# Attention stage: the pair sums, x plus them and residual plus shift move from GpSimd to VectorE; GpSimd issues its gathers in one run

## The chip, the cores and the metric

One core of a Trainium2 chip runs the whole program. The metric is the device time of one execution in microseconds (us). TensorE (PE in the rows), VectorE (DVE), ScalarE (ACT), GpSimd (POOL) and SyncE (SP, which issues most DMAs) each work through a queue of their own, strictly in order, and meet at semaphores.

## The reference

The program is a graph transformer of four sublayers over 8 graphs of 1024 nodes with 128 features. The change lies in the third, a multi-head attention over the graph's adjacency, and in what it takes over from the second, a mixture of experts whose output is `x + shared + routed`; a row's two routed parts lie somewhere in a table in memory.

```
x = x + shared(x) + routed(x)                      # the end of sublayer 2
xn = layernorm(x)
X, q, k = heads(lrelu(xn @ W_lin + b_lin)), heads(lrelu(xn @ W_q)), heads(lrelu(xn @ W_k))   # 4 heads
att = sigmoid(q k^T * scale)
adj_h = adj * att
deg = sum(adj_h, -1);  dis = where(deg > 0, deg ** -0.5, 0)
Y = (dis_row * adj_h * dis_col) @ X
x = x + layernorm(Y) * ln_g + ln_b                 # sublayer 3
```

## The kernel before

**The stage.** `attention_gnn_stage` (lines 1108 to 1592) runs a pipeline over graphs: iteration `i` (0 to 9) of every engine's outer loop holds 16 steps `n`, two halves of the queries by eight tiles of keys. In a step TensorE makes the scores of four heads (L1317, into the single PSUM tile `S`), ScalarE takes their sigmoid (L1420, into `AH`), VectorE multiplies by the adjacency (L1450, `multiply`, 128x2048 elements), and TensorE sums the products two steps later into degrees (`degrees`, L1344) and eighteen steps later multiplies them with X (`products`, L1330). So iteration `i` holds the scores of graph `i`, most products of graph `i - 1` and the output of graph `i - 2`.

**Side work.** At most steps TensorE has one more product for a neighbouring graph (`SIDE`, lines 1070 and 1071): transposes of degrees, outputs and inputs, and the projections k, q and X. All go into one PSUM tile `M`; `side` waits until the one before has been read (`side_free`). Degrees of the first half are transposed at step 10 (`deg0`), VectorE reads them there (`read_degrees`, L1493 and L1494), and TensorE's next side product is `q0` at step 11.

**The inputs.** x of a graph is what sublayer 2 left in memory plus two gathered rows per node. GpSimd gathers (L1242): 16 indirect DMAs a graph, 8 tiles for each of the tables `Gt[0]` and `Gt[1]`. `gather(i, part)` waits until x of graph `i - 1` is ready (`x_ready`), since both tables are used again. Then `Gt[0] += Gt[1]` and `X += Gt[0]`. For graphs 1 and 2 VectorE does both (`DVE_SUMS = 3`, `stats_x`, L1456 and L1458), in iterations 0 and 1 at steps 3 and 4 (`STATS_AT`). For graphs 3 to 7 GpSimd does them (`combine`, L1251 and L1254), after the last gather, at the end of iteration `i - 2`; VectorE then takes the statistics of x at step 0 of the next iteration (`stats_x`, L1460).

**The output.** `finish` (L1525, step 13) multiplies the normalized Y and adds R, the residual, to which GpSimd has added `shift` (ln_b) at L1288; R is loaded at step 2.

**GpSimd's order in an iteration** is written out by hand (lines 1264 to 1299): four gathers, the power for x's norm (`norm_in.power`, L136), the power of the second half's degrees (`root`, L1234), four gathers, the addition to R, four gathers, the power for Y's norm, the power of the first half's degrees, four gathers, `combine`. VectorE's order is that of lines 1551 to 1592.

Of the kernel before, what the change touches and what calls it, by code (L numbers as in the profile page):

```python
# [1073 lines left out]
def is_graph(i):  # L1074
    return 0 <= i < B
# [32 lines left out]
def attention_gnn_stage(nc, x_in, ys, slots, kept, X, W, Gt, xnT, Wc, YT, dis_last, x_out, adjT, b_lin, ln_g, ln_b, W_x, b_xT, W_sliceT, b_slice,  # L1108
# [6 lines left out]
    with ExitStack() as ctx:  # L1115
# [109 lines left out]
        def _(pool):  # L1225
# [3 lines left out]
            pool.wait_ge(consts, 1)  # L1229
            wide = lambda a: a[:, :].unsqueeze(1).to_broadcast([P, T, D])  # L1230

# [5 lines left out]
            def gather(i, part):  # L1237
                if is_graph(i):
                    wait(pool, x_ready, i - 1)
                    for m in part:  # L1240
                        k, t = divmod(m, T)
                        pool.indirect_dma_start(  # L1242
                            Gt[k][:, t, :], None, ys,
                            bass.IndirectOffsetOnAxis(ap=slots[:, k, T * i + t:T * i + t + 1], axis=0),
                            bounds_check=limit).then_inc(gathered, 16)

            def combine(i):
                if i < DVE_SUMS:
                    return
                pool.wait_ge(gathered, 256 * i + 256)  # L1250
                pool.tensor_tensor(Gt[0][:, :, :], Gt[0][:, :, :], Gt[1][:, :, :], ALU.add).then_inc(pair_ready, 1)  # L1251
                pool.wait_ge(pair_ready, i - DVE_SUMS + 1)
                pool.wait_ge(x_loaded, 16 * i)
                pool.tensor_tensor(X[:, :, :], X[:, :, :], Gt[0][:, :, :], ALU.add).then_inc(x_ready, 1)  # L1254

            gather(1, range(SECOND, 16))
            combine(1)
            gather(2, range(2))
# [3 lines left out]
            gather(2, range(10, 16))  # L1262
            combine(2)
            for i in range(1, B + 2):
# [17 lines left out]
                if i > 1 and is_graph(i - 1):  # L1282
                    root(i - 1, 1)
                gather(i + 2, range(4, 8))
                if is_graph(i - 2) and i - 2 < B - 1:
                    pool.wait_ge(w_loaded, 48)
                    pool.wait_ge(r_loaded, 16 * (i - 1))
                    pool.tensor_tensor(R[:, :, :], R[:, :, :], wide(shift), ALU.add).then_inc(shifted, 1)  # L1288
                gather(i + 2, range(8, 12))
                if is_graph(i - 2) and i - 2 < B - 1:  # L1290
# [4 lines left out]
                if is_graph(i):  # L1295
                    root(i, 0)
                gather(i + 2, range(12, 16))
                if is_graph(i + 2):
                    combine(i + 2)

# [141 lines left out]
        def _(dve):  # L1442
# [3 lines left out]
            def multiply(g):  # L1446
# [4 lines left out]
                                  ALU.mult).then_inc(ah_dve, 1)  # L1451

            def stats_x(i):
                if i < DVE_SUMS:
                    dve.wait_ge(gathered, 256 * i + 256)
                    chain.link(dve.tensor_tensor(Gt[0][:, :, :], Gt[0][:, :, :], Gt[1][:, :, :], ALU.add))  # L1456
                    dve.wait_ge(x_loaded, 16 * i)
                    dve.tensor_tensor(X[:, :, :], X[:, :, :], Gt[0][:, :, :], ALU.add).then_inc(x_ready, 1)  # L1458
                if i < B:
                    dve.wait_ge(x_ready, i)  # L1460
                else:
                    dve.wait_ge(x_loaded, 16 * B)
                norm_in.stats(dve, X, i - 1, (i - 1) % 2)
# [87 lines left out]
            for i in range(B + 2):  # L1551
                for n in range(STEPS):
# [26 lines left out]
                    if n == 12 and i + 1 == B:  # L1579
                        read_fold()  # L1580
                    if n == 8 and is_graph(i - 2) and i - 2 < B - 1:
                        stats_y(i - 2)
# [8 lines left out]
                    if n == 15 and is_graph(i):  # L1591
                        scale_X(i, 0)


# [911 lines left out]
```

## Time and profile before

| | us |
|---|---|
| runs shown, median of 3 | 1518.17 (1517.6 to 1520.04) |
| profiled execution, its own time | 1518.51 |
| its span | 1516.8 |
| attention stage, from TensorE's first scores to the next stage's first product | 667.2 to 1187.1 of the span |
| whole span, busy: TensorE, VectorE, ScalarE, GpSimd | 1400.9, 1014.1, 748.0, 695.2 |

A row of a timeline gives the start in us from the span's start, the time of the instruction (or of several alike that follow one another, `x8`), its engine, its line, what it writes and reads, the shape, and in brackets how long the engine was idle before it and who ended that. TensorE's four heads run side by side, so a step's scores, degrees or products stand as one row of 8 records. A row of a stretch gives each engine's busy time and, as PEclk, TensorE's granted clock as a share of full speed.

### The profile page before, as it was taken

Reading aid. Unit: us, or ns where it says so; the run is one execution under the profiler, and the core shown is the slowest. Engines: PE = TensorE matmul, PEld = TensorE weight load, DVE = VectorE, ACT = ScalarE, POOL = GpSimd, SP = SyncE. Lnnn points to the kernel's source line nnn. Section 1 sums busy time; section 2 is a strip of 40 time slices with the busy share of each in tenths; the row PEclk is TensorE's granted clock in tenths of the full one; section 3 lists DMA queues with packets and bytes.
Section 4 is the critical chain, followed back from the end, with each engine's and each line's share of the span. In section 5 each row is a group of like instructions: output and inputs, shape, how many; then the busy total and the mean of one; then the engine's idle time right before and its main releaser. Section 6 shows DMA issues by size and latency. Waiting matters only on the chain. (4 is left out here: it accounts for less than half of the span.)

```text
span 1516.8 us, 25067 instructions
## 1 busy us (share of the span) xinstructions
PE 1400.9 (92%) x9010; PEld 811.6 (54%) x9010; DVE 1014.1 (67%) x2212; ACT 748.0 (49%) x1184; POOL 695.2 (46%) x500
## 2 busy tenths in 40 slices
PE   4999999899999999988898999999999879999998
PEld 1455455669999999642222222222222457773488
DVE  2467776533333333259869999999998699967732
ACT  2465655634444444345565555655554467872110
POOL 1117776750000000567588879776124588971000
PEclk9999999999999999999999999999999999999999
DMA  9747737276778775544334433433332221004024
GB/s 294 268 167 276 265 120 232 87 194 191 228 228 233 233 231 180 167 136 126 94 94 127 140 104 119 122 120 113 91 92 63 93 72 43 15 1 91 1 88 138
DMA packets 207600, 215.26 MB, mean 142 GB/s; under 512 B 23270, under 2 KB 164710, under 8 KB 207477
## 3 DMA queue, kind: packets, MB, share of 16 engines
q1 hardware_dynamic: 199284, 196.81, 42.7%
q0 software_dynamic: 8192, 16.86, 3.6%
q8 instruction: 72, 1.18, 0.3%
q14 instruction: 52, 0.42, 0.1%
HBM read 168.54 MB, written 45.07 MB: 141 GB/s over the span
## 5 line engine op out<-in xcount | busy, mean ns | idle before, releaser
L1420 ACT ACTIVATE c_AH<-c_S 128x2048 f32<-128x2048 f32 x128 | 240.6, 1879 | 217.4 <-PE c_S L1317 217.4
L1450 DVE TENSOR_TENSOR c_AH<-c_AH,c_A 128x2048 f32<-128x2048 f32 x128 | 310.5, 2432 | 28.2 <-ACT c_AH L1420 20.9
L810 ACT ACTIVATE a_A<-a_DG,a_A 128x256 f32<-128x256 f32 (+1 forms) x192 | 93.8, 527 | 208.2 <-PE a_DG L677 206.9
L1242 POOL DMA_INDIRECT G<-ys,slots x102 | 167.6, 1644 | 46.4 <-issue 26.9
L530 POOL DMA_INDIRECT rows<-a_S,a_slots x128 | 134.1, 1047 | 50.0 <-issue 38.1
L1344 PE MATMUL c_DG<-c_AH,c_ones 128*32 128x512 f32 x1024 | 137.3, 608 | 16.6 <-DVE c_AH L1450 16.6
L557 POOL DMA_INDIRECT a_A<-ys,slots x16 | 16.4, 1024 | 292.6 <-DMA ys<-a_A 288.1
L1330 PE MATMUL c_YA<-c_AH,c_XT 128*32 128x512 f32 x1024 | 134.0, 604 | 8.8 <-DVE c_XT L1503 8.8
L1317 PE MATMUL c_S<-c_Q,c_K 32*128 32x512 f32 x928 | 132.9, 642 | 8.0 <-ACT c_AH L1420 3.6
L648 PE MATMUL a_AG<-a_A,x 128*128 128x512 f32 x256 | 114.1, 599 | 5.1 <-DVE a_Z L891 5.1
L677 PE MATMUL a_DG<-a_A 128*128 128x256 f32 (+1 forms) x336 | 99.9, 420 | 7.0 <-ACT a_A L810 6.0
L690 PE MATMUL a_AG<-a_A 128*128 128x128 f32 x848 | 103.0, 277 | 0.0
L690 PEld LDWEIGHTS a_AG<-a_A 128*128 128x128 f32 x848 | 100.0, 194 | 3.5 <-issue 3.4
L690 PE MATMUL a_TP<-a_A 128*128 128x128 f32 x800 | 96.3, 275 | 0.0
L690 PEld LDWEIGHTS a_TP<-a_A 128*128 128x128 f32 x800 | 93.2, 192 | 2.9 <-issue 2.9
L1317 PEld LDWEIGHTS c_S<-c_Q,c_K 32*128 32x128 f32 x928 | 36.7, 184 | 107.8 <-ACT c_AH L1420 51.1
L677 PE MATMUL a_FG<-a_A 128*128 128x256 f32 (+1 forms) x312 | 86.0, 398 | 0.0
L648 PEld LDWEIGHTS a_AG<-a_A,x 128*128 128x128 f32 x256 | 47.3, 190 | 69.5 <-issue 59.4
L1344 PEld LDWEIGHTS c_DG<-c_AH,c_ones 128*32 128x32 f32 x1024 | 20.3, 108 | 116.1 <-issue 79.4
L985 DVE COPY a_A<-a_AG 128x256 f32<-128x256 f32 x71 | 30.2, 425 | 74.8 <-PE a_AG L658 74.8
L1700 POOL TENSOR_TENSOR s_SW<-s_SW,s_top 128x512 f32<-128x512 f32 x64 | 66.8, 1045 | 24.5 <-DVE s_top L1886 24.0
L810 ACT ACTIVATE a_A<-a_FG,a_A 128x256 f32<-128x256 f32 (+1 forms) x156 | 73.9, 494 | 2.4 <-PE a_FG L677 2.4
(393 smaller groups left out, 2573.7 us busy)
## 6 DMA issues: line engine op xcount, KB each, us to landing
a_A<-in_dram SPq DMA_DIRECT2D x72, 578.0 KB, 4.0
a_A<-in_dram SPq DMA_DIRECT2D x32, 1024.0 KB, 9.5
c_A<-in_dram SPq DMA_DIRECT2D x128, 256.0 KB, 2.8
a_A<-rows SPq DMA_DIRECT2D x71, 129.0 KB, 3.3
ys<-a_A SPq DMA_DIRECT2D x71, 128.0 KB, 2.4
a_X<-in_dram SPq DMA_DIRECT2D x8, 512.0 KB, 12.7
a_R<-in_dram SPq DMA_DIRECT2D x8, 512.0 KB, 5.0
stream<-a_R SPq DMA_DIRECT2D x8, 512.0 KB, 10.0
```

Of the source, the lines that this page charges most:

```text
L530: pool.indirect_dma_start(rows, bass.IndirectOffsetOnAxis(ap=slots[:, k, T * i + t:T * i + t + 1], axis=0), S[i % 3][k][:, t, :], None, bo ...
L648: mm = pe.matmul(AG[:, half(h)], F[:, t, :], adj(i)[:, t, half(h)], start=(t == 0), stop=(t == T - 1))
L677: pe.matmul(up_bank(g, f)[:, 0:n], w_of(g)[:, f * P:(f + 1) * P], xT_of(g)[:, 0:n], start=True, stop=True).then_inc(up_psum, 1)
L690: mm = pe.matmul(YB[g % 2][:, t, :], hT[g % 2][:, f, t * P:(t + 1) * P], w_of(g)[:, F_N + FT + f * D:F_N + FT + (f + 1) * D], start=(f == ...
L810: act.activation(hT[g % 2][:, f, 0:size(g)], up_bank(g, f)[:, 0:size(g)], ACT.Gelu, bias=w_of(g)[:, F_N + f:F_N + f + 1]).then_inc(h_ready, 1)
L1242: pool.indirect_dma_start(Gt[k][:, t, :], None, ys, bass.IndirectOffsetOnAxis(ap=slots[:, k, T * i + t:T * i + t + 1], axis=0), bounds_che ...
L1317: mm = pe.matmul(S[:, h, :], keys[rows, t * P:(t + 1) * P], queries[rows, :], start=True, stop=True)
L1330: mm = pe.matmul(YA[h * HD:(h + 1) * HD, half, :], XT[:, t, h * HD:(h + 1) * HD], ah[:, h, :], start=(t == 0), stop=(t == T - 1))
L1344: mm = pe.matmul(DG[h * HD:(h + 1) * HD, :], ones[:, :], ah[:, h, :], start=(t == 0), stop=(t == T - 1))
L1420: act.activation(AH[g % UNITS][:, :, :], S[:, :, :], ACT.Sigmoid, scale=HD ** -0.5).then_inc(att_ready, 1)
L1450: dve.tensor_tensor(ah[:, :, :], ah[:, :, :], A[g % ADJ_BUFS][:, :].unsqueeze(1).to_broadcast([P, HEADS, HALF]), ALU.mult).then_inc(ah_dve, 1)
L1700: pool.tensor_tensor(SW[k][:, :, :], SW[k][:, :, :], top[n % 3][:, :].unsqueeze(2).to_broadcast([P, SH, G_N]), ALU.subtract).then_inc(cent ...
```

## The change

The sums of gathered rows, x plus that sum, and R plus `shift` are made by VectorE for all graphs: `add_pair(i + 2)` after the multiply of step 9 of iteration `i`, `add_x(i + 2)` after step 15's scaling, `shift_R(i - 2)` after the multiply of step 5. `combine` goes. GpSimd's last twelve gathers of a graph follow one another, after the power of the second half's degrees; in iteration 1 all but the first do, in two pieces around a power. The waits are those of the data: `add_pair` waits for all 16 gathers of its graph.

```diff
--- before.py
+++ after.py
@@ -1227,7 +1227,6 @@
             pool.memset(power[:, :], -0.5).then_inc(consts, 1)
             pool.memset(ones[:, :], 1.0).then_inc(consts, 1)
             pool.wait_ge(consts, 1)
-            wide = lambda a: a[:, :].unsqueeze(1).to_broadcast([P, T, D])
 
             def root(i, half):
                 pool.wait_ge(deg_ready, 2 * i + half + 1)
@@ -1244,23 +1243,12 @@
                             bass.IndirectOffsetOnAxis(ap=slots[:, k, T * i + t:T * i + t + 1], axis=0),
                             bounds_check=limit).then_inc(gathered, 16)
 
-            def combine(i):
-                if i < DVE_SUMS:
-                    return
-                pool.wait_ge(gathered, 256 * i + 256)
-                pool.tensor_tensor(Gt[0][:, :, :], Gt[0][:, :, :], Gt[1][:, :, :], ALU.add).then_inc(pair_ready, 1)
-                pool.wait_ge(pair_ready, i - DVE_SUMS + 1)
-                pool.wait_ge(x_loaded, 16 * i)
-                pool.tensor_tensor(X[:, :, :], X[:, :, :], Gt[0][:, :, :], ALU.add).then_inc(x_ready, 1)
-
             gather(1, range(SECOND, 16))
-            combine(1)
             gather(2, range(2))
             norm_in.power(pool, power, 0, 0)
             gather(2, range(2, 10))
             root(0, 0)
             gather(2, range(10, 16))
-            combine(2)
             for i in range(1, B + 2):
                 if i == 1:
                     root(0, 1)
@@ -1281,12 +1269,7 @@
                     pool.wait_ge(fold_consts, 4)
                 if i > 1 and is_graph(i - 1):
                     root(i - 1, 1)
-                gather(i + 2, range(4, 8))
-                if is_graph(i - 2) and i - 2 < B - 1:
-                    pool.wait_ge(w_loaded, 48)
-                    pool.wait_ge(r_loaded, 16 * (i - 1))
-                    pool.tensor_tensor(R[:, :, :], R[:, :, :], wide(shift), ALU.add).then_inc(shifted, 1)
-                gather(i + 2, range(8, 12))
+                gather(i + 2, range(4, 16))
                 if is_graph(i - 2) and i - 2 < B - 1:
                     norm_y.power(pool, power, i - 2, i % 2)
                 if i == B - 1:
@@ -1294,9 +1277,6 @@
                     pool.tensor_tensor(temp[:, :], temp[:, :], minus[:, :], ALU.pow).then_inc(temp_ready, 1)
                 if is_graph(i):
                     root(i, 0)
-                gather(i + 2, range(12, 16))
-                if is_graph(i + 2):
-                    combine(i + 2)
 
         @block.tensor
         def _(pe):
@@ -1450,12 +1430,23 @@
                 dve.tensor_tensor(ah[:, :, :], ah[:, :, :], A[g % ADJ_BUFS][:, :].unsqueeze(1).to_broadcast([P, HEADS, HALF]),
                                   ALU.mult).then_inc(ah_dve, 1)
 
+            def add_pair(i):
+                dve.wait_ge(gathered, 256 * i + 256)
+                dve.tensor_tensor(Gt[0][:, :, :], Gt[0][:, :, :], Gt[1][:, :, :], ALU.add).then_inc(pair_ready, 1)
+
+            def add_x(i):
+                dve.wait_ge(pair_ready, i)
+                dve.wait_ge(x_loaded, 16 * i)
+                dve.tensor_tensor(X[:, :, :], X[:, :, :], Gt[0][:, :, :], ALU.add).then_inc(x_ready, 1)
+
+            def shift_R(i):
+                dve.wait_ge(r_loaded, 16 * i + 16)
+                dve.tensor_tensor(R[:, :, :], R[:, :, :], shift[:, :].unsqueeze(1).to_broadcast([P, T, D]), ALU.add).then_inc(shifted, 1)
+
             def stats_x(i):
                 if i < DVE_SUMS:
-                    dve.wait_ge(gathered, 256 * i + 256)
-                    chain.link(dve.tensor_tensor(Gt[0][:, :, :], Gt[0][:, :, :], Gt[1][:, :, :], ALU.add))
-                    dve.wait_ge(x_loaded, 16 * i)
-                    dve.tensor_tensor(X[:, :, :], X[:, :, :], Gt[0][:, :, :], ALU.add).then_inc(x_ready, 1)
+                    add_pair(i)
+                    add_x(i)
                 if i < B:
                     dve.wait_ge(x_ready, i)
                 else:
@@ -1578,6 +1569,10 @@
                         fold_weights()
                     if n == 12 and i + 1 == B:
                         read_fold()
+                    if n == 5 and is_graph(i - 2) and i - 2 < B - 1:
+                        shift_R(i - 2)
+                    if n == 9 and DVE_SUMS <= i + 2 < B:
+                        add_pair(i + 2)
                     if n == 8 and is_graph(i - 2) and i - 2 < B - 1:
                         stats_y(i - 2)
                     if n in (10, 11) and is_graph(i - 2) and i - 2 < B - 1:
@@ -1590,6 +1585,8 @@
                         leak_qk(K, i + 1, "k0")
                     if n == 15 and is_graph(i):
                         scale_X(i, 0)
+                    if n == 15 and DVE_SUMS <= i + 2 < B:
+                        add_x(i + 2)
 
 
 KT = INNER // P
```

How the order moves, at three places. First VectorE in iteration 1, steps 6 to 11 (`c_XR` is X before scaling, `c_deg` and `c_mask` the degrees' read, `G` the gathered rows). Before:

```order
L1450 TENSOR_TENSOR c_AH<-c_AH,c_A 128x2048
L142 TENSOR_SCALAR x<-x,c_imean,c_irstd 128x128 x8
L1546 TENSOR_TENSOR c_XR<-c_M,c_bias 128x512
L1535 SCALAR_TENSOR_TENSOR c_XR<-c_XR 128x512
L1450 TENSOR_TENSOR c_AH<-c_AH,c_A 128x2048 x3
L1493 TENSOR_SCALAR c_deg<-c_M 128x16
L1494 TENSOR_SCALAR c_mask<-c_M 128x16
L1450 TENSOR_TENSOR c_AH<-c_AH,c_A 128x2048 x3
```

and in the change:

```order
L1430 TENSOR_TENSOR c_AH<-c_AH,c_A 128x2048
L142 TENSOR_SCALAR x<-x,c_imean,c_irstd 128x128 x8
L1537 TENSOR_TENSOR c_XR<-c_M,c_bias 128x512
L1526 SCALAR_TENSOR_TENSOR c_XR<-c_XR 128x512
L1430 TENSOR_TENSOR c_AH<-c_AH,c_A 128x2048 x3
L1435 TENSOR_TENSOR G<-G 128x1024
L1484 TENSOR_SCALAR c_deg<-c_M 128x16
L1485 TENSOR_SCALAR c_mask<-c_M 128x16
L1430 TENSOR_TENSOR c_AH<-c_AH,c_A 128x2048 x3
```

The pair sum of graph 3 (`G<-G`) now stands between the multiply of step 9 and the degrees' read of step 10; in iterations 2 to 5 it stands at the same place for graphs 4 to 7.

Second, GpSimd in one of the iterations 2 to 5, from the four gathers behind x of the graph before to the end. Before:

```order
L1242 DMA G<-ys,slots 128x128 x4
L136 TENSOR_TENSOR c_irstd<-c_ive,c_power 128x8
L1234 TENSOR_TENSOR c_raw<-c_deg,c_power 128x16
L1242 DMA G<-ys,slots 128x128 x4
L1288 TENSOR_TENSOR c_R<-c_R,c_shift 128x1024
L1242 DMA G<-ys,slots 128x128 x4
L136 TENSOR_TENSOR c_yrstd<-c_yve,c_power 128x8
L1234 TENSOR_TENSOR c_raw<-c_deg,c_power 128x16
L1242 DMA G<-ys,slots 128x128 x4
L1251 TENSOR_TENSOR G<-G 128x1024
L1254 TENSOR_TENSOR x<-x,G 128x1024
```

and in the change:

```order
L1241 DMA G<-ys,slots 128x128 x4
L136 TENSOR_TENSOR c_irstd<-c_ive,c_power 128x8
L1233 TENSOR_TENSOR c_raw<-c_deg,c_power 128x16
L1241 DMA G<-ys,slots 128x128 x12
L136 TENSOR_TENSOR c_yrstd<-c_yve,c_power 128x8
L1233 TENSOR_TENSOR c_raw<-c_deg,c_power 128x16
```

The three wide additions are gone, and the last four gathers come ahead of two powers that they followed.

Third, VectorE from step 14 of one of these iterations to step 0 of the next. Now:

```order
L1430 TENSOR_TENSOR c_AH<-c_AH,c_A 128x2048
L1526 SCALAR_TENSOR_TENSOR c_K<-c_K 128x512
L1430 TENSOR_TENSOR c_AH<-c_AH,c_A 128x2048
L1491 TENSOR_TENSOR c_dis<-c_raw,c_mask 128x16
L1494 TENSOR_TENSOR c_XT<-c_XR,c_dis 128x512
L1440 TENSOR_TENSOR x<-x,G 128x1024
L1430 TENSOR_TENSOR c_AH<-c_AH,c_A 128x2048
L124 BN_STATS c_ist<-x 128x6 x8
```

`x<-x,G` is new between step 15's scaling (`c_XT`) and step 0's multiply; the statistics of x follow behind that multiply as before.

## Rows read from the trace of the kernel before

**Rows 1.** Busy time by stretch, one iteration with all side work; columns named above.
```profile
core 0: us, PE busy (x) PEld busy (x) DVE busy (x) ACT busy (x) POOL busy (x), PEclk, DMA share, GB/s
855.00:917.00 62.00, 58.30 (x428) 15.98 (x424) 60.54 (x87) 34.87 (x26) 49.43 (x24) 1.00 0.40 120
```

**Rows 2.** Timeline of PE, step 0's scores of graphs 2 to 4, 6, 7: start, duration, ..., [idle before].
```profile
785.39 1.14 PE L1317 MATMUL c_S<-c_Q,c_K 32*128 32x512 f32 x8 [0.24 <-ACT c_AH L1420]
...
849.16 1.14 PE L1317 MATMUL c_S<-c_Q,c_K 32*128 32x512 f32 x8 [0.24 <-DVE c_K L1535]
...
911.85 1.14 PE L1317 MATMUL c_S<-c_Q,c_K 32*128 32x512 f32 x8 [0.24 <-DVE c_K L1535]
...
1037.22 1.14 PE L1317 MATMUL c_S<-c_Q,c_K 32*128 32x512 f32 x8 [0.24 <-DVE c_K L1535]
...
1102.43 1.14 PE L1317 MATMUL c_S<-c_Q,c_K 32*128 32x512 f32 x8 [0.24 <-DVE c_K L1535]
```

**Rows 3.** Timeline of PE, iteration 3: degree products that waited for a multiply.
```profile
858.76 1.06 PE L1344 MATMUL c_DG<-c_AH,c_ones 128*32 128x512 f32 x8 [0.16 <-DVE c_AH L1450]
...
863.88 1.07 PE L1344 MATMUL c_DG<-c_AH,c_ones 128*32 128x512 f32 x8 [1.40 <-DVE c_AH L1450]
...
880.08 1.07 PE L1344 MATMUL c_DG<-c_AH,c_ones 128*32 128x512 f32 x8 [0.98 <-DVE c_AH L1450]
```

**Rows 4.** Timeline of DVE, iterations 2 and 3: multiplies and scalings, held and free.
```profile
849.12 4.31 DVE L1450 TENSOR_TENSOR c_AH<-c_AH,c_A 128x2048 f32<-128x2048 f32 x1
...
853.35 2.33 DVE L1500 TENSOR_TENSOR c_dis<-c_raw,c_mask 128x16 f32<-128x16 f32 x1
...
861.54 2.29 DVE L1450 TENSOR_TENSOR c_AH<-c_AH,c_A 128x2048 f32<-128x2048 f32 x1
...
863.90 2.28 DVE L1450 TENSOR_TENSOR c_AH<-c_AH,c_A 128x2048 f32<-128x2048 f32 x1
...
875.32 4.70 DVE L1450 TENSOR_TENSOR c_AH<-c_AH,c_A 128x2048 f32<-128x2048 f32 x1
...
901.41 2.29 DVE L1450 TENSOR_TENSOR c_AH<-c_AH,c_A 128x2048 f32<-128x2048 f32 x1 [0.77 <-ACT c_AH L1420]
...
1104.59 0.17 DVE L1500 TENSOR_TENSOR c_dis<-c_raw,c_mask 128x16 f32<-128x16 f32 x1
```

**Rows 5.** Timeline of POOL, iteration 3: powers, a gather, the additions to R and of pairs.
```profile
862.53 2.83 POOL L136 TENSOR_TENSOR c_irstd<-c_ive,c_power 128x8 f32<-128x8 f32 x1
865.35 3.60 POOL L1234 TENSOR_TENSOR c_raw<-c_deg,c_power 128x16 f32<-128x16 f32 x1
...
874.46 1.01 POOL L1242 DMA_INDIRECT G<-ys,slots  x1 [0.30 <-issue]
875.48 2.38 POOL L1288 TENSOR_TENSOR c_R<-c_R,c_shift 128x1024 f32<-128x1024 f32 x1
...
909.71 4.25 POOL L1251 TENSOR_TENSOR G<-G 128x1024 f32<-128x1024 f32 x1 [1.99 <-DMA G<-ys,slots]
```

**Rows 6.** Timeline of DVE, iteration 1: the pair sum of graph 2.
```profile
745.03 1.22 DVE L1456 TENSOR_TENSOR G<-G 128x1024 f32<-128x1024 f32 x1
```

**Rows 7.** Timelines of DVE, PE and POOL, iteration 1, steps 7 to 15.
```profile
759.08 6.69 DVE L1450 TENSOR_TENSOR c_AH<-c_AH,c_A 128x2048 f32<-128x2048 f32 x3
...
769.71 1.12 PE L1376 MATMUL c_M<-xnT,W 128*128 128x512 f32 x2
...
764.77 1.90 POOL L1242 DMA_INDIRECT G<-ys,slots  x1 [0.30 <-issue]
...
790.35 2.74 POOL L1251 TENSOR_TENSOR G<-G 128x1024 f32<-128x1024 f32 x1 [1.82 <-DMA G<-ys,slots]
```

**Rows 8.** TensorE after waits: busy time by stretch at the stage's start; timeline of PE.
```profile
667.00:674.00 7.00, 6.78 (x20) 1.99 (x20) 2.51 (x2) 3.02 (x3) 5.33 (x6) 0.53 0.63 187
...
801.18 1.06 PE L1344 MATMUL c_DG<-c_AH,c_ones 128*32 128x512 f32 x8 [2.76 <-DVE c_AH L1450]
...
1062.91 1.94 PE L1330 MATMUL c_YA<-c_AH,c_XT 128*32 128x512 f32 x8 [2.52 <-DVE c_XT L1503]
```

**Rows 9.** Timeline of DVE, the stage's last iteration: a scaling.
```profile
1170.47 2.31 DVE L1500 TENSOR_TENSOR dis_last<-c_raw,c_mask 128x16 f32<-128x16 f32 x1 [0.91 <-POOL c_raw L1234]
```

## Prediction

> **What bounds the kernel now.** The change touches only the attention stage, which takes roughly a third of the run, so I read that stage alone: first its busy time, then TensorE in order of time, then VectorE and GpSimd at the same moments. An iteration `i` is 16 steps; step `n` multiplies one tile of graph `i` by its adjacency. In an iteration with all its side work TensorE is busy 58.3 of 62 us and VectorE 60.5 of 62 [rows 1]: two engines are nearly full, and neither has room for a wait.
>
> The iteration's length is the distance between the first score products of two graphs: 62.69 us for iteration 3, 251.83 for iterations 2 to 5 together, 65.21 for iteration 6 [rows 2]. TensorE's rows in iteration 3 show where it stops: 0.16, 1.40 and 0.98 us, 2.54 in all, until VectorE has multiplied a tile [rows 3]. So VectorE runs late, and its rows say why. A multiply takes 2.29 us, but one took 4.31 and another 4.70, and a scaling of 16 elements, elsewhere 0.17, took 2.33 [rows 4]. At those moments GpSimd had its three wide additions under way: the addition to R at 875.48 took 2.38 us, and the multiply issued at 875.32 ended only after it [rows 4, 5]. The three held VectorE for 2.02, 2.16 and 2.41 us, 6.59 per iteration.
>
> **What the change costs and saves.** *The additions.* VectorE adds 1024 elements in 1.22 us [rows 6], so three cost it 3.7 us where it now loses 6.6. That alone takes away TensorE's three waits: an iteration would shrink from 62.69 to about 60.1.
>
> *The new wait.* Two of the additions are now queued between VectorE's own steps. `add_x`, after step 15, waits only for a load issued four steps earlier, and `shift_R` at step 5 for one issued three steps earlier: nothing. SyncE's store of x waits for `add_x`, which comes earlier than GpSimd's addition did: nothing. `add_pair` at step 9 waits until all 16 gathers of graph i+2 have landed, and behind it on VectorE stand the degrees' read (which frees the bank that TensorE's next side product, at step 11, must write) and every later multiply. GpSimd, which did this waiting before, kept nobody.
>
> *Iteration 1.* Graph 3's gathers may start only when x of graph 2 is ready, and in this iteration VectorE makes that at step 4 instead of before step 0. VectorE has done multiply 9 at 765.77; the seventh gather was issued at 764.77 and ended at 766.67 [rows 7]. Nine more remain. With VectorE idle each takes 1.01 and 0.30 to the next [rows 5], so the last ends at 766.97 + 8 x 1.32 + 1.01 = 778.5. Before, the sum started 1.82 to 1.99 after a last gather's end [rows 5, 7]: landed at 780.4. Addition and degrees' read add 1.6: the bank is free at 782.0. TensorE wanted it at 769.71 [rows 7], so it stops for 12.3 us. At the stage's start, when TensorE comes from an idle stretch, the granted clock was 0.53 of full over 7 us, hardly above the lower of its two levels [rows 8]; that loses 7 x 0.47 = 3.3, of which I take 3.0. Iteration 1: **+15.3**. Bounds: 12.3 without the clock, 17 if gathers run on at a loaded pace for a while.
>
> *Iterations 2 to 5.* Here all hangs on w, the time that VectorE waits at `add_pair`. I count from the start of multiply 15 of the iteration before (849.12 in the trace), and move VectorE's rows by what is taken and added. The two stalls ahead fall away and `add_x` comes in: multiplies 0 to 3 start 3.0 earlier, at 4.2, 9.4, 11.7 and 15.3 (multiply 1 stood at 861.54 - 849.12 = 12.4 [rows 4]). Multiply 4 must wait for its sigmoid, 18.8; 5 follows at 24.5; the third stall goes and `shift_R` comes: 6 to 9 start at 29.1, 32.7, 34.9, 39.5. `add_pair` is reached at **41.7**.
> GpSimd: a gather issued during a VectorE operation on two SBUF tensors goes on only when that ends, and ends 0.9 later (issued at 764.77, multiply over at 765.77, ended at 766.67 [rows 7]); one issued during VectorE's normalization takes 1.01 [rows 5]. The two powers behave alike: issued at 862.53 and 865.35 during multiplies that ended at 863.83 and 866.18 [rows 4, 5], they ended 1.53 and 2.77 after those. x is ready at 4.3; the first four gathers end at 7.4, 8.7, 10.3, 12.6, the powers at 15.6 and 20.4, the run of twelve at 22.0, 23.3, 24.6, 27.7, 29.0, 32.4, 33.7, 35.9, 38.1, 39.4, 42.7, 44.0. With 2.0 to land: 46.0, so w = 4.3. The sixth misses the gap ahead of multiply 6 by less than 0.1; if it slips through, the last ends at 42.7 and w = 3.0. I take w = 3.6. VectorE's slack does not hide it: at step 12 it waits 0.77 for a sigmoid [rows 4], and it is some 0.5 further ahead of TensorE by then, but the addition itself takes 1.2 of that. The K product's leak at step 14 and the next graph's first scores then come w later, less about 0.1. An iteration is 60.1 + 3.5 = 63.6; four are 254.4 against 251.8: **+2.6**. Bounds per iteration: 60.1 (w = 0) and 65.8 (w = 4.3 and 1.5 for a fallen clock, below).
>
> A rule speaks to w. The Trainium skill (DMA: Bandwidth & Descriptors, § SWDGE vs HWDGE vs iDMA) says GpSimd writes the descriptors of such transfers into rings in SBUF, and that VectorE locks it out of them during its 2-port modes. By its letter a tensor_tensor, which has no such mode, would hold no gather, w would be 0 and the sum -3.1; the gather of 1.90 us at 764.77 speaks against it.
>
> *Iteration 6.* No gathers are left, so no wait; TensorE's waits on VectorE there, 2.52 us in one [rows 8], go: 65.21 becomes 60.1, **-5.1**. Iteration 7 already waits for sigmoids where the addition comes in: 0.
>
> *The tail.* At 1170.47 the last scaling, on TensorE's path, was held for 2.31 us by GpSimd's last addition to R, where 0.17 is its own time [rows 4, 9]; VectorE now makes that addition behind it. The stage's last store keeps some of the gain: **-1.9**.
>
> *The run of gathers on GpSimd* moves two powers behind it (of y's variance and of the first half's degrees). They are wanted at steps 13 and 15; the run's end at 44.0 falls at step 10. Cost 0; were the cover gone, it would add to w.
>
> Sum: 15.3 + 2.6 - 5.1 - 1.9 = **+10.9 us**. The profiled execution took 1518.51 us (span 1516.8 and 1.7 around it), 0.3 above the median of the runs shown; 1518.5 + 10.9 = **1529.4**.
>
> **The rivals.**
> *Gathers in time (faster).* If the twelve land by 41.7, w is 0: 4 x 60.1 = 240.4, -11.4, and in all -3.1: **1515.4**. It decides whether the last gather ends by 39.7, 4.3 sooner than laid out, that is, with two or three held gathers fewer. For it: the layout turns on tenths, as the sixth gather shows. Against it: VectorE now runs more two-tensor operations, and gathers are held by just those. Half-way, w = 1, an iteration is 61.0, four are 7.8 less, and the sum is +0.5: **1519.0**.
> *The clock falls again.* After 2.52 us of waiting in iteration 6 the next products took 1.94 us for 1.06 [rows 3, 8]; after 2.76 in iteration 2 they did not slow [rows 8]. With w = 4.3 TensorE stops about 3.2 us at step 11. If that costs 1.5 in each of four iterations, 65.8 each: 15.3 + 11.4 - 7.0 = +19.7, **1538.2**.
> *No wait anywhere,* graph 3's gathers included: -11.4 - 5.1 - 1.9 = -18.4, **1500.1**. Nothing in the rows lets nine gathers land in no time.
> *The change does not free VectorE,* because something else held it: iterations 2 to 6 keep their waits and gain 3.7 us of work each, over 1540. The coincidence of rows 4 and 5 speaks against it.
>
> **How the numbers follow.** Forecast (w of 2 to 4.3) 0.57; clock 0.18; half-way 0.11; in time 0.09; no wait 0.03; not freed 0.02. The time is the forecast's, 1529.4. The range, 1517 to 1539, takes in the half-way case, both values of w, iteration 1's bounds and the clock case; left out are the three small cases and what lies above. Within 0.2% (3.0 us, about what a measurement can tell from no change) means 1515.2 to 1521.2: same 0.11; faster 0.12; slower 0.77.
>
> **What would show it.** In iteration 1 VectorE's `G<-G` should be preceded by an idle of some 14 us until the gathers' DMA, and TensorE's q0 product by some 12, with a lower clock behind it. In iterations 2 to 5 `G<-G` should follow an idle of 3 to 4, and no multiply should exceed 2.3. Iteration 6 should take about 60 and show no wait over 0.6. I am wrong if iterations 2 to 5 show no idle ahead of `G<-G`, if iteration 1 is no longer than before, or if multiplies still take 4 us.

## The result and the profile after

The changed kernel takes 1536.3 us, median of 8 runs (1531.71 to 1542.84), against 1519.68 for the kernel before beside it (8 runs, 1517.6 to 1522.83): a ratio of 1.011, 95% interval 1.0091 to 1.013, slower by about 16.6 us. The forecast was 1529.4, range 1517 to 1539. The profiled execution of the changed kernel took 1538.03 us, 19.5 above that of before.

The waits of the attention stage, per engine (what waited, for what; us in total, times, longest), show where:

```profile
DVE G L1435 <- DMA G<-ys,slots: 34.6, 5, 14.4
...
PE c_M L1356 <- DVE c_mask L1485: 27.5, 5, 11.8
PE c_DG L1324 <- DVE c_AH L1430: 4.2, 5, 2.3
```

VectorE's pair addition now waits five times for the gathers' DMA, 34.6 us in all, and TensorE's q0 product five times for the bank that VectorE has not read. What the change was to remove is gone: TensorE's wait for multiplied tiles, 4.2 us after, had been this in the kernel before:

```profile
PE c_DG L1344 <- DVE c_AH L1450: 16.6, 18, 2.8
```

The first score products of graph 1 in the kernel before, which [rows 2] does not show, and below them those of graphs 1, 2, 6 and 7 in the changed kernel:

```profile
724.70 1.14 PE L1317 MATMUL c_S<-c_Q,c_K 32*128 32x512 f32 x8 [1.09 <-ACT c_AH L1420]
```

```profile
727.63 1.14 PE L1297 MATMUL c_S<-c_Q,c_K 32*128 32x512 f32 x8 [1.09 <-ACT c_AH L1400]
...
802.38 1.14 PE L1297 MATMUL c_S<-c_Q,c_K 32*128 32x512 f32 x8 [0.24 <-ACT c_AH L1400]
...
1065.33 1.14 PE L1297 MATMUL c_S<-c_Q,c_K 32*128 32x512 f32 x8 [0.24 <-DVE c_K L1526]
...
1125.21 1.14 PE L1297 MATMUL c_S<-c_Q,c_K 32*128 32x512 f32 x8 [0.24 <-DVE c_K L1526]
```

So iteration 1 takes 802.38 - 727.63 = 74.75 us (785.39 - 724.70 = 60.69 before), iterations 2 to 5 together 1065.33 - 802.38 = 262.95 (251.83), iteration 6 59.88 (65.21). VectorE in iteration 1, then in iteration 2 at steps 5 and 9:

```profile
783.09 1.22 DVE L1435 TENSOR_TENSOR G<-G 128x1024 f32<-128x1024 f32 x1 [14.39 <-DMA G<-ys,slots]
...
826.80 2.28 DVE L1430 TENSOR_TENSOR c_AH<-c_AH,c_A 128x2048 f32<-128x2048 f32 x1
829.00 1.22 DVE L1444 TENSOR_TENSOR c_R<-c_R,c_shift 128x1024 f32<-128x1024 f32 x1
...
849.29 1.23 DVE L1435 TENSOR_TENSOR G<-G 128x1024 f32<-128x1024 f32 x1 [5.21 <-DMA G<-ys,slots]
```

A multiply takes 2.28 (2287 ns is the page's mean over all 128), `shift_R` and `G<-G` 1.22 to 1.23: the three long holds of [rows 4] are gone. `G<-G` was ready to run at 849.29 - 5.21 = 844.08, and the degrees' read behind it had to wait as well. GpSimd's last gather of graph 3, the fourth of the twelve for graph 4, and its last:

```profile
780.52 1.02 POOL L1241 DMA_INDIRECT G<-ys,slots  x1 [0.30 <-issue]
...
827.30 3.80 POOL L1241 DMA_INDIRECT G<-ys,slots  x1 [0.30 <-issue]
...
845.27 1.01 POOL L1241 DMA_INDIRECT G<-ys,slots  x1 [0.30 <-issue]
```

The fourth was issued during multiply 5 and ended only after `shift_R`, which follows without a gap, 3.80 us. The last one's end is at 846.28, and `G<-G` starts 3.01 us after it; in iteration 1 that was 783.09 - 781.54 = 1.55. TensorE at step 11 of iterations 1, 2 and 3:

```profile
784.54 2.08 PE L1356 MATMUL c_M<-xnT,W 128*128 128x512 f32 x2 [11.82 <-DVE c_mask L1485]
786.54 1.94 PE L1310 MATMUL c_YA<-c_AH,c_XT 128*32 128x512 f32 x8
...
850.74 2.08 PE L1356 MATMUL c_M<-xnT,W 128*128 128x512 f32 x2 [4.09 <-DVE c_mask L1485]
852.74 1.66 PE L1310 MATMUL c_YA<-c_AH,c_XT 128*32 128x512 f32 x8
...
916.08 2.07 PE L1356 MATMUL c_M<-xnT,W 128*128 128x512 f32 x2 [3.86 <-DVE c_mask L1485]
918.08 1.94 PE L1310 MATMUL c_YA<-c_AH,c_XT 128*32 128x512 f32 x8
919.95 2.09 PE L1297 MATMUL c_S<-c_Q,c_K 32*128 32x512 f32 x8
```

It stops for 11.82, 4.09 and 3.86 us, then its next products (q0, the products with X, the scores) take up to twice their 1.12, 1.06 and 1.14 us. The stretches behind the first and third of these stops (columns: stretch, its length, busy time of each engine, granted clock of TensorE, DMA share, GB/s):

```profile
core 0: us, PE busy (x) PEld busy (x) DVE busy (x) ACT busy (x) POOL busy (x), PEclk, DMA share, GB/s
781.00:788.00 7.00, 3.46 (x10) 0.70 (x10) 4.91 (x5) 0.60 (x1) 4.06 (x2) 0.50 0.09 24
916.00:922.00 6.00, 5.92 (x22) 1.25 (x23) 6.00 (x10) 0.60 (x1) 4.95 (x1) 0.50 0.15 46
```

The granted clock of both stretches is 0.50, the lower of the two levels, after TensorE had stood idle; behind the second stop it is back up sooner, and the scores that follow at 854.33 take 1.14 again.

### The profile page after: what moved, and what is told of

Read it like the earlier page. It is cut to its first block and busy times, and to the rows that moved or that the text cites. A ratio compares the mean times of both kernels' runs of the same rounds, so it can differ in the third digit from the quotient of the medians.

```text
span 1536.3 us, 25060 instructions
## 1 busy us (share of the span) xinstructions
PE 1407.0 (92%) x9010; PEld 811.4 (53%) x9010; DVE 1001.2 (65%) x2229; ACT 747.9 (49%) x1184; POOL 645.2 (42%) x483
## 5 line engine op out<-in xcount | busy, mean ns | idle before, releaser
L1430 DVE TENSOR_TENSOR c_AH<-c_AH,c_A 128x2048 f32<-128x2048 f32 x128 | 291.8, 2287 | 34.3 <-ACT c_AH L1400 33.7
L1310 PE MATMUL c_YA<-c_AH,c_XT 128*32 128x512 f32 x1024 | 137.2, 617 | 4.1 <-DVE c_XT L1494 4.1
L1233 POOL TENSOR_TENSOR c_raw<-c_deg,c_power 128x16 f32<-128x16 f32 x16 | 70.7, 4420 | 31.8 <-DVE c_deg L1484 31.7
```

The costliest lines, as they stand in the source:

```text
L1233: pool.tensor_tensor(raw[:, tiles(half), :], deg[:, tiles(half), :], power[:, :].rearrange("p (t h) -> p t h", h=HEADS)[:, tiles(half), :] ...
L1310: mm = pe.matmul(YA[h * HD:(h + 1) * HD, half, :], XT[:, t, h * HD:(h + 1) * HD], ah[:, h, :], start=(t == 0), stop=(t == T - 1))
L1430: dve.tensor_tensor(ah[:, :, :], ah[:, :, :], A[g % ADJ_BUFS][:, :].unsqueeze(1).to_broadcast([P, HEADS, HALF]), ALU.mult).then_inc(ah_dve, 1)
```

## Experiments

Iteration lengths below are distances between first score products in the profiled execution; "2 to 5" is the sum of four, 251.83 before and 262.95 after.

| run | us, median | ratio to before (95%) | iteration 1 | 2 to 5 | 6 |
|---|---|---|---|---|---|
| changed kernel | 1536.30 | 1.011 (1.0091 to 1.013) | 74.75 | 262.95 | 59.88 |
| 1: pair at step 15 | 1503.54 | 0.9897 (0.9883 to 0.9911) | 60.69 | 243.03 | 59.89 |
| 2: graph 3's alone | 1524.89 | 1.0033 (1.002 to 1.0046) | 60.69 | 266.16 | 59.87 |
| 3: graphs 4 to 7 alone | 1515.96 | 0.9978 (0.9967 to 0.999) | 75.07 | 240.81 | 59.88 |
| 4: before, one run | 1536.13 | 1.0116 (1.0099 to 1.0133) | 60.69 | 269.16 | 61.47 |
| 5: pair at 15, old gather order | 1502.22 | 0.9901 (0.9881 to 0.9921) | 60.70 | 243.57 | 59.87 |
| 6: shift at step 9 | 1532.63 | 1.0103 (1.0083 to 1.0123) | 74.63 | 260.81 | 59.87 |
| 7: x loaded at step 13 | 1527.49 | 1.0066 (1.0044 to 1.0088) | 74.32 | 256.14 | 59.87 |
| 8: before, shift on VectorE | 1508.69 | 0.9943 (0.9927 to 0.9959) | 60.68 | 247.91 | 61.64 |
| 9: pair at step 10 | 1515.50 | 0.9974 (0.9964 to 0.9984) | 60.69 | 253.86 | 59.87 |
| 10: pair at step 11 | 1499.99 | 0.9871 (0.9854 to 0.9887) | 60.66 | 241.76 | 59.87 |
| 11: pair at step 13 | 1505.03 | 0.9915 (0.9896 to 0.9933) | 60.67 | 246.03 | 59.87 |

**1 to 3: is it the wait, or the additions' work?** The pair's addition is put at step 15 for all graphs, for graph 3 alone, and for the others alone.

```diff
-                    if n == 9 and DVE_SUMS <= i + 2 < B:
+                    if n == 15 and DVE_SUMS <= i + 2 < B:                        # 1
+                    if n == (15 if i == 1 else 9) and DVE_SUMS <= i + 2 < B:     # 2
+                    if n == (9 if i == 1 else 15) and DVE_SUMS <= i + 2 < B:     # 3
                         add_pair(i + 2)
```

> The pair's addition stands at step 15, right ahead of the addition to x, in all graphs; all else is as in the changed kernel. Theory (the loss is VectorE waiting in order behind the gathers at step 9): the waits of 14.4 and 4.9 to 5.2 us go, because at step 15 the gathers of iterations 2 to 5 have long landed; iterations 2 to 5 take about 60.1 us each instead of 65.3 to 66.6, iteration 1 loses at most 2 us, and the time is 1500 to 1504, 15 to 18 us below the kernel before. Rival 1 (three additions are simply too much work for VectorE, wherever they stand): the time stays at 1530 to 1538. Rival 2 (the wait only moves: held gathers make VectorE wait at step 15 as well): G<-G at step 15 follows an idle of 3 us or more in each of iterations 2 to 5, and the time is 1512 to 1525.

> Only graph 3's pair addition (iteration 1) moves from step 9 to step 15; those of graphs 4 to 7 stay at step 9. Theory: iteration 1 gives back its 14 us (60.7 to 62.7 instead of 74.75), iterations 2 to 5 keep about 65.7 each, and the time is 1521 to 1525, 2 to 6 us above the kernel before. Rival (with VectorE at work again the nine late gathers are held so long that it waits for them at step 15 too): iteration 1 keeps 5 us or more of its loss, 1527 to 1533.

> The reverse: graph 3's pair addition stays at step 9 of iteration 1, those of graphs 4 to 7 move to step 15. Theory: iteration 1 keeps its loss of 14 us, iterations 2 to 5 take 60.1 each instead of 65.7, 22 us less than the changed kernel: 1513 to 1517, 2 to 6 us below the kernel before. Rival (the additions' work or the held gathers set iterations 2 to 5, the place of the wait does not): they keep over 63 us each and the time is 1525 or more.

All three times lie where the theory put them. With the same additions on the same engine, six steps later, iterations 3 to 5 take 60.31 us each, and `G<-G` follows its multiply without a gap. (It stands right behind multiply 15 and ahead of the scaling, not right ahead of the addition to x as the first expectation says.) VectorE at the end of iteration 1 and of iteration 4 of run 1:

```profile
788.73 0.18 DVE L1491 TENSOR_TENSOR dis_last<-c_raw,c_mask 128x16 f32<-128x16 f32 x1 [1.67 <-POOL c_raw L1233]
...
966.34 2.29 DVE L1430 TENSOR_TENSOR c_AH<-c_AH,c_A 128x2048 f32<-128x2048 f32 x1
968.55 1.22 DVE L1435 TENSOR_TENSOR G<-G 128x1024 f32<-128x1024 f32 x1
```

So the additions' work is not the price, the wait is, and its two parts nearly add up: 1 saves 32.8 us against the changed kernel, 2 and 3 save 11.4 and 20.3. Two things were not foreseen. In run 1 iteration 2 still takes 62.09 us: the power of graph 1's degrees stands behind the late gathers on GpSimd, and VectorE's scaling waits 1.67 us for it (the first row above). And in run 2 iteration 2 takes 68.60 instead of the changed kernel's 65.58, so part of what iteration 1 gives back is lost there: its first six steps already take 25.09 us, where those of the changed kernel took 22.88.

**4 and 5: what the one run costs.** Run 4 puts it into the kernel before, without the rest of the change. With it the addition to R comes to stand ahead of the run, right behind a power, and not behind the run as the expectation says. Run 5 takes it out of run 1 (gathers 12 to 15 stand behind the two powers again).

```diff
 # 4, on the kernel before
-                gather(i + 2, range(4, 8))
...
-                gather(i + 2, range(8, 12))
+                gather(i + 2, range(4, 16))
...
-                gather(i + 2, range(12, 16))
 # 5, on run 1
-                gather(i + 2, range(4, 16))
+                gather(i + 2, range(4, 12))
...
                     root(i, 0)
+                gather(i + 2, range(12, 16))
```

> The kernel before with one part of the change alone: GpSimd issues gathers 4 to 15 in one run, the addition to R and the two powers behind it; its three additions stay on GpSimd. Theory (the run costs nothing, since the powers are wanted only at steps 13 and 15): within 3 us of the kernel before, iterations 2 to 5 within 0.7 us of 62.96 each. Rival (the run delays the powers or the addition to R until VectorE waits for them): 2 us or more in each of iterations 2 to 5, 8 to 20 us slower.

> The pair's addition at step 15 as in the first experiment, and GpSimd's last four gathers (12 to 15) again behind the two powers, as in the kernel before; the three additions stay on VectorE. Theory (the one run costs or gives nothing once no wide addition is left on GpSimd; the 16.7 us that it cost the kernel before came from where its two additions then fell): the last gathers land some 55 of 60 us into iterations 2 to 5, ahead of step 15, these stay at 60.3 each and the time is within 3 us of that run, 1500 to 1507. Rival (the run itself delays what stands behind it): without it the time is 4 us or more below that run, under 1499.5. Second rival (the last four come too late for step 15): 2 us or more are lost in each of iterations 2 to 5, 1511 or more.

On run 4 my theory was wrong: 16.7 us are lost. VectorE, then GpSimd, then TensorE, early in iteration 2 and at the end of iteration 3:

```profile
792.46 2.35 DVE L1498 TENSOR_TENSOR dis_last<-c_raw,c_mask 128x16 f32<-128x16 f32 x1 [2.82 <-POOL c_raw L1234]
...
813.73 2.31 DVE L1498 TENSOR_TENSOR dis_last<-c_raw,c_mask 128x16 f32<-128x16 f32 x1 [0.45 <-POOL c_raw L1234]
...
908.96 5.36 DVE L1519 SCALAR_TENSOR_TENSOR c_Y<-c_Y,c_ymean,c_gain 128x128 f32<-128x128 f32 x4
...
916.45 2.87 DVE L1533 SCALAR_TENSOR_TENSOR c_Q<-c_Q 128x512 f32<-128x512 f32 x1
```

```profile
787.41 5.02 POOL L1234 TENSOR_TENSOR c_raw<-c_deg,c_power 128x16 f32<-128x16 f32 x1
...
906.92 4.88 POOL L1234 TENSOR_TENSOR c_raw<-c_deg,c_power 128x16 f32<-128x16 f32 x1
911.77 2.39 POOL L1251 TENSOR_TENSOR G<-G 128x1024 f32<-128x1024 f32 x1
914.25 4.52 POOL L1254 TENSOR_TENSOR x<-x,G 128x1024 f32<-128x1024 f32 x1
```

```profile
921.57 1.94 PE L1342 MATMUL c_DG<-c_AH,c_ones 128*32 128x512 f32 x8 [1.99 <-DVE c_AH L1448]
...
926.47 1.14 PE L1315 MATMUL c_S<-c_Q,c_K 32*128 32x512 f32 x8 [1.38 <-DVE c_K L1533]
```

Late gathers push the power of the degrees to 787.41, where it takes 5.02 us; VectorE's scaling waits 2.82 for it and is then held 2.35 by the addition behind it. In the same iteration the addition to R, in its new place, holds another scaling for 2.31 (row 813.73), and TensorE stops 3.15 us for that, which is the addition's move and not the run's. Iteration 2 takes 74.04 us instead of 63.77; how much of this each of the two costs is not shown. In later iterations GpSimd's two additions come right behind the powers and fall on steps 11 and 12. There the leak of Q (its leaky ReLU) takes 2.87 us for 0.69, beside the addition to x, and the four subtractions with gain 5.36 for 1.13. Of these four the last alone takes 2.44, beside the pair's addition. The first takes 2.47 too, but it ends at 911.43, before that addition begins, while the power of 906.92 is under way; what holds it is not shown, as in the changed kernel the four take 1.13 (at 852.80) with the same power under way. The next multiply and the K leak are late, and TensorE waits 1.99 and 1.38 us for them (1.99 and 2.98 in iteration 4). Iterations 3 to 5 take 65.04 instead of 62.69. Run 5 shows the other side: without additions on GpSimd the order of its gathers is worth nothing in iterations 3 to 5, 60.26 against 60.31 us, and the two times' intervals overlap; only graph 3's pair then waits 2.46 us at step 15, and iteration 2 takes 62.80 instead of 62.09.

**6 and 7: why the wait was 5.0 and not 3.6.** Run 6 moves `shift_R` to step 9, behind the multiply; it stands ahead of the pair's addition there, not behind it as the expectation says, so that it runs inside the wait. Run 7 moves SyncE's load of x from step 11 to step 13.

```diff
 # 6
-                    if n == 5 and is_graph(i - 2) and i - 2 < B - 1:
+                    if n == 9 and is_graph(i - 2) and i - 2 < B - 1:
                         shift_R(i - 2)
 # 7
-                    if n == 11 and is_graph(i + 2):
+                    if n == 13 and is_graph(i + 2):
                         load_x(i + 2)
```

> The changed kernel with VectorE's addition to R moved from step 5 to step 9, right behind the pair's addition; pair at step 9 as in the change. Theory (that addition, back to back with multiply 5, held the fourth gather of the twelve for 3.80 us and so makes the last one land later): the gather is over 0.9 us sooner or more, and the last lands 0.9 to 2.2 us sooner, since others are held by the addition too; the addition now stands behind the wait and costs 1.2 us there, which VectorE's slack behind it partly hides. Iterations 2 to 5 take 64.3 to 66.0 us each (65.7 on the mean before), the time is 1529 to 1537. What decides is the trace: no gather of 3.8 us ahead of multiply 6, and the last gather's end nearer to the iteration's start. Rival (the next multiply held it, and the addition had no part): the fourth gather keeps 3.8 us and the last one's end stays where it was within 0.3 us.

> The changed kernel with SyncE's load of x (512 KB, issued at step 11, while the last gathers land) issued at step 13. Theory (the gathers land 2.7 to 3.0 us after the last one's end in iterations 2 to 5, against 1.55 in iteration 1, because the DMA engines are busy with that load): the landing falls to 1.5 to 2.1 us, VectorE's wait at the pair's addition from about 5.0 to 3.7 to 4.2, iterations 2 to 5 to 64 to 65 us each, and the time to 1530 to 1534. Rival (the landing is long because the gathers themselves are queued behind one another): landing and time stay within 0.3 us and 2 us of the changed kernel's.

Run 6, the fourth and the last gather of iteration 3 (first scores at 860.10):

```profile
885.01 2.66 POOL L1241 DMA_INDIRECT G<-ys,slots  x1 [0.30 <-issue]
...
902.56 1.01 POOL L1241 DMA_INDIRECT G<-ys,slots  x1 [0.30 <-issue]
```

The fourth takes 2.66 instead of 3.80, so `shift_R` did hold it. But the last ends 43.5 us into the iteration instead of 43.9: others were held in its place, and of the 0.9 to 2.2 us that I expected 0.4 came. The time's interval overlaps that of the changed kernel; the fourth gather's hold is not where the longer wait came from.

Run 7 does tell: the share of DMA engines busy in 40 slices of the 4 us around the last gathers' landing in iteration 3, and what SyncE's queue q1 took of it, first in the changed kernel (911 to 915), then in run 7 (904 to 908), and behind them run 7's last gather and pair addition:

```profile
DMA  7888888887889999999699999994000000000000
q1 hardware_dynamic: 1157, 0.73, 60.2%
```

```profile
DMA  8888494100009970000000000000000000000000
q1 hardware_dynamic: 81, 0.13, 8.7%
```

```profile
903.55 1.01 POOL L1241 DMA_INDIRECT G<-ys,slots  x1 [0.30 <-issue]
```

```profile
906.20 1.22 DVE L1435 TENSOR_TENSOR G<-G 128x1024 f32<-128x1024 f32 x1 [3.84 <-DMA G<-ys,slots]
```

With the load of x out of the way (SyncE issues it at 910.05 in the changed kernel, at 913.45 in run 7) the landing, from the last gather's end to `G<-G`, takes 906.20 - 904.56 = 1.64 us instead of 2.78, about as in iteration 1, where the DMA engines were nearly idle too. The wait falls to 3.7 to 3.9 and the iteration to 64.0 on the mean; the time came out 2.5 us below the lower end I gave. TensorE's stop is 2.6 to 2.75 us then. In iterations 2 and 5 the product right behind it is slow already (1.46 and 2.08), in iteration 3 only those behind q0 are (1.79, then 2.06), and in iteration 4 none is. The products behind q0 in iterations 3 and 4:

```profile
908.71 1.79 PE L1310 MATMUL c_YA<-c_AH,c_XT 128*32 128x512 f32 x8
...
973.05 1.06 PE L1310 MATMUL c_YA<-c_AH,c_XT 128*32 128x512 f32 x8
```

Iteration 4 is also the shortest of the four, 63.43 us against 64.14 to 64.31 with about the same wait. The Trainium skill (DMA: Bandwidth & Descriptors, § Issuing engines are not separate DMA queues) says that DMAs of all issuing engines end up on the same 16 DMA engines and interleave there; the two windows above agree, with 2.78 against 1.64 us.

**8: one addition alone.** The kernel before, with `shift_R` on VectorE at step 5 and nothing else.

```diff
-                    pool.tensor_tensor(R[:, :, :], R[:, :, :], wide(shift), ALU.add).then_inc(shifted, 1)
...
+                    if n == 5 and is_graph(i - 2) and i - 2 < B - 1:
+                        shift_R(i - 2)
```

> The kernel before with the addition to R alone moved to VectorE (step 5); pair and x additions and GpSimd's order of gathers stay. Theory (each of GpSimd's wide additions holds VectorE for 2.0 to 2.4 us, in place of 1.2 of its own): VectorE wins 0.8 us per iteration at the multiply that stood at 4.31 us, iterations 2 to 6 take 0.3 to 0.9 us less each, the stage's last scaling falls from 2.31 to 0.17 us, and the time falls by 3 to 7 us, to 1512 to 1517. Rival (GpSimd's addition overlaps the multiply and holds it by nothing of its own): the time stays within 2 us of the kernel before, or rises by 1.2 us per iteration.

The direction is the theory's, the size forecast was too small: the median is 9.4 us below that of the kernel before beside it, where I gave 3 to 7, and iterations 1 to 6 are 7.5 us shorter together. VectorE in iteration 3, multiplies 0 and 5 and the addition:

```profile
846.84 4.30 DVE L1446 TENSOR_TENSOR c_AH<-c_AH,c_A 128x2048 f32<-128x2048 f32 x1
...
873.04 2.28 DVE L1446 TENSOR_TENSOR c_AH<-c_AH,c_A 128x2048 f32<-128x2048 f32 x1
875.24 1.22 DVE L1451 TENSOR_TENSOR c_R<-c_R,c_shift 128x1024 f32<-128x1024 f32 x1
```

Multiply 5 is free, multiply 0 still held by GpSimd's addition to x. Iterations 3 to 5 take 61.64 us, 1.05 less, a little over what I gave. Most of the gain beyond the forecast is iteration 6: 61.64 instead of 65.21, since TensorE's wait of 2.52 us and the slower products behind it [rows 8] go altogether, where I had counted 0.9 at most.

**9 to 11: from which step on is it free?** Graph 3's pair stays at step 15; those of graphs 4 to 7 go to step 10, 11 and 13.

```diff
-                    if n == 9 and DVE_SUMS <= i + 2 < B:
+                    if n == (15 if i == 1 else 10) and DVE_SUMS <= i + 2 < B:    # 9; 10: else 11; 11: else 13
```

> As the first experiment (graph 3's pair addition at step 15 of iteration 1), but those of graphs 4 to 7 at step 10, one step later than in the change: the degrees' read, which frees the PSUM bank, now stands ahead of the wait. Theory (VectorE's whole queue waits, but with the bank free TensorE's q0 product at step 11 is not held, and one step more has passed): VectorE waits 2 to 3.5 us at the addition, TensorE does not stop at q0 and 0.5 to 2.5 us at multiplies, iterations 2 to 5 take 61 to 62.8 each, the time is 1505 to 1513. Rival 1 (the bank is beside the point, the wait on VectorE alone is the price): 63.5 us or more each, 1516 or more. Rival 2 (the gathers have landed by then): no wait, 60.3 each, 1500 to 1504.5.

> The same with graphs 4 to 7 at step 11. Theory: in the first experiment the last gather ended 45.4 us after the iteration's start and VectorE is done with step 11 at 49.1; with 1.6 to 3.0 us of landing it waits 0 to 0.5 us, iterations 2 to 5 take 59.9 to 60.6 each and the time is 1500 to 1505, as with step 15. Rival (gathers are held longer by the addition's earlier place, so it still waits over 1 us): 61.5 us or more each, 1506 or more.

> The same with graphs 4 to 7 at step 13. Theory: no wait; step 15 no longer holds two additions in a row, which cost the start of the next iteration 0.43 us (60.31 instead of 59.88 us); iterations 2 to 5 take 59.9 to 60.3 each, the time is 1499 to 1503, the best of all or level with step 15. Rival (TensorE needs VectorE just as much at step 13, ahead of the K product's leak): 60.8 us or more each, 1505 or more.

Run 9, VectorE at step 10 and TensorE at q0, the next multiply and the next graph's first scores:

```profile
898.57 1.23 DVE L1435 TENSOR_TENSOR G<-G 128x1024 f32<-128x1024 f32 x1 [3.10 <-DMA G<-ys,slots]
```

```profile
895.61 1.12 PE L1356 MATMUL c_M<-xnT,W 128*128 128x512 f32 x2
...
903.11 1.06 PE L1324 MATMUL c_DG<-c_AH,c_ones 128*32 128x512 f32 x8 [1.16 <-DVE c_AH L1430]
...
914.07 1.14 PE L1297 MATMUL c_S<-c_Q,c_K 32*128 32x512 f32 x8 [1.77 <-DVE c_K L1526]
```

The bank is free, as the theory has it: q0 at 895.61 waits for nothing, and no product slows. But the wait of 3.1 to 3.5 us is not hidden by that. TensorE loses it a little later, at a multiply (1.16) and at the K leak (1.77): iterations 3 to 5 take 62.85 on the mean, 2.97 over the 59.88 of run 10, for a wait of 3.3 on their mean. So what costs is VectorE's lost time, by whichever product TensorE comes to feel it. The time, 1515.5, lies between the theory's and the rival's. Run 10, VectorE at step 11 and GpSimd's last gather in iteration 3:

```profile
892.71 1.24 DVE L1435 TENSOR_TENSOR G<-G 128x1024 f32<-128x1024 f32 x1
```

```profile
888.05 2.06 POOL L1241 DMA_INDIRECT G<-ys,slots  x1 [0.30 <-issue]
```

The last gather ends at 890.11, VectorE is done with multiply 11 at 892.7, and the addition follows at once. The margin is small: 2.60 us lie between, and landings in run 9, one step earlier, took 2.2 to 2.7. This is the lowest time of all, 19 us below the kernel before and 36 below the changed one. In run 11 the rival was right: at step 13 the addition stands one multiply ahead of the K leak, and each iteration's first scores wait for it, which makes 60.95 us out of 59.88:

```profile
907.52 1.14 PE L1297 MATMUL c_S<-c_Q,c_K 32*128 32x512 f32 x8 [1.31 <-DVE c_K L1526]
```

## Why the prediction came out as it did

The order of things was as forecast: VectorE freed, TensorE's old waits gone, and a dearer new wait at `add_pair`. One term of the sum, the price of that wait in iterations 2 to 5, was far too small, and the time lies near the upper end of the range. The signs that were named came, but for the idle ahead of `G<-G` in iterations 2 to 5, 4.9 to 5.2 us instead of 3 to 4. Of the terms:

*Iteration 1:* +15.3 forecast, 74.75 - 60.69 = +14.1 measured. The stop was 11.82 us (12.3), which leaves 2.2 for the clock behind it (3.0).

*Iterations 2 to 5:* +2.6 forecast, +11.1 measured; this is the term that was mis-sized. `add_pair` was reached at 844.08 - 802.34 = 41.7, as laid out, and the last gather ended at 43.9 (44.0 laid out), though not gather by gather: the fourth was held longer and the sixth less. Three things were off. I took w = 3.6, half-way between the layout's 4.3 and a luckier one, where the layout itself came true. The landing took 2.7 to 3.0 us and not 2.0: the 2.0 was measured [rows 5] at the iteration's end, four steps behind the load of x, and the change moved the last gathers to that load (run 7). So w was 5.21, 4.98, 5.12 and 4.86, 1.44 above the forecast on the mean. And products slowed behind each of the four stops, which I had as a rival: 65.74 - (60.1 + 5.04 - 0.1) leaves 0.70 an iteration for the clock, half of the rival's 1.5. That is a remainder and hangs on the 60.1: with the 60.31 of run 1 or the 59.88 of run 10 in its place it would be 0.5 or 0.9. Runs 6 and 7 bear the size out: the one iteration in each in which no product slows takes 64.03 and 63.43 us, the others 64.97 to 66.56 and 64.14 to 64.31. With 0.70, 4 x (1.44 + 0.70) = 8.6 us, which is the difference.

*Iteration 6:* -5.1 forecast, -5.3 measured. *The tail:* -1.9 forecast; the products end 2.15 us sooner after the last graph's first scores, but the next stage's first product then waits 4.1 us instead of 3.0 for the sequencer, so -1.1: that stage starts 6.1 us after the last store is issued, as before, and the store gains only 1.1, since VectorE's addition to R now stands ahead of Y's statistics. *The run of gathers:* 0 forecast; run 5 bears that out for a GpSimd without additions, run 4 shows that it does not hold with them.

The sum of the measured terms is +18.8. The rest of the 19.5 between the two executions lies outside the stage: iteration 1 began 2.9 later and the rest ran 2.1 shorter. Among the eleven other runs that begin lies anywhere from 720.2 to 726.7, whatever was changed, so this is not the change's.

Of the rivals, "the clock falls again" gave 1538.2, and the profiled execution took 1538.03. That nearness is luck: its two terms were both off, w 4.3 for 5.04 and the clock 1.5 for some 0.7. "Gathers in time" needed the addition later than step 9 for graphs 4 to 7, and "no wait anywhere" for graph 3 as well. Where the runs made that true, both sums held: run 3, with no wait left in iterations 2 to 5, took 1515.96 us (1515.4), and run 10, with none over 0.1 us for any of these graphs, 1499.99 (1500.1). The Trainium skill's rule (DMA: Bandwidth & Descriptors, § SWDGE vs HWDGE vs iDMA) that VectorE locks GpSimd out of the descriptor rings during 2-port modes made w zero, taken by its letter; the gathers held through multiplies and `shift_R`, 3.80 us for 1.01, and run 6, where one of them shortens to 2.66 once `shift_R` is gone, go against that reading.

## What to carry to other kernels

Before a waiting instruction is moved to an engine that works in order, list what stands behind it there, and lay out when the thing awaited lands against when the engine gets there: here two steps (six for graph 3) decided between 16.6 us lost and 19 won, with the same work. A landing time holds for the traffic beside which it was measured; look at what the move brings it beside. And test a change's parts one by one: `shift_R` alone won 9.4 us, the run of gathers, with GpSimd's additions still there, lost 16.7, and in the whole neither shows.

## What the runs showed that was not expected

The landing of the last gathers nearly doubles beside a load: 1.55 us in iteration 1 of the changed kernel and 1.64 in run 7, with the DMA engines nearly idle, 2.65 to 3.01 in iterations 2 to 5 of the changed kernel, beside the load of x (512 KB). A wide addition on GpSimd holds not only VectorE's wide multiplies but short operations too: in run 4 a subtraction of 0.34 us took 2.44, and the leak of Q 2.87 for 0.69. And nearly equal stops of TensorE are not followed by equal clocks: after 2.6 to 2.75 us of idling products slowed in three iterations of run 7 and kept full speed in the fourth, which was 0.7 to 0.9 us shorter. What decides between them these runs leave open.
